# Graph network on one core: in the first layer's softmax-and-sum loop the carry of a group is closed one step later

**Trace summary.** How to read it: one execution, slowest core, us unless ns; L and a number is a source line. 1 busy time by engine, 2 the same in 40 slices (tenths; PEclk the granted TensorE clock), 3 DMA queues, 4 the chain that set the end, 5 groups by cost and what they waited for, 6 DMA issues and landing times.

```text
span 8083.8 us, 234952 instructions
## 1 busy us (share of the span) xinstructions
PE 6388.1 (79%) x80590; PEld 5474.3 (68%) x80590; DVE 6085.1 (75%) x21048; ACT 3465.6 (43%) x7642; POOL 5211.3 (64%) x5432
## 2 busy tenths in 40 slices
PE   3676666766666886888859999799979999687776
PEld 2566656665665664555538989698968898576665
DVE  9666665555556997888878888688868888599996
ACT  0222222222222333666645555455545555455553
POOL 1777777777774223777747777577757777476664
PEclk9755555556556787888879999899989999788887
DMA  1100002000001222222211111111111111112221
GB/s 56 60 2 2 2 12 26 16 16 16 16 16 43 49 48 57 39 39 38 38 24 30 29 29 29 25 29 29 29 25 29 29 29 29 39 36 36 36 35 33
DMA packets 492181, 242.77 MB, mean 30 GB/s; under 512 B 267378, under 2 KB 476392, under 8 KB 489255
## 3 DMA queue, kind: packets, MB, share of 16 engines
q1 hardware_dynamic: 318928, 149.99, 8.1%
q0 software_dynamic: 173184, 91.94, 7.7%
HBM read 170.73 MB, written 70.71 MB: 30 GB/s over the span
## 4 chain that ended last, share of the span: by engine, by line
PE 29%; DVE 21%; issue 18%; POOL 17%; DMA 7%; ACT 4%; SPq 2%; DVEq 2%; POOLq 0%; ACTq 0%
PE bank L1685 15%; POOL d_sorted L628 8%; POOL d_slots L628 7%; PE bank L1584 4%; DVE comb L1292 4%; DMA d_sorted<-row_st,pos_st 3%; PE bank L1550 3%; DVE comb L1316 2%; PE bank L1663 2%; DVE window L1333 2%; ACT conv L1824 2%; POOL comb L663 2%; DVE conv L1129 1%; DVE conv L1080 1%; DMA comb<-d_lo_a 1%
## 5 line engine op out<-in xcount | busy, mean ns | idle before, releaser
L653 POOL DMA_INDIRECT rows<-d_tab,idx_st x3321 | 3174.9, 956 | 1432.6 <-issue 885.0
L1897 ACT ACTIVATE conv<-bank 128x512 f32<-128x512 f32 x1476 | 1395.8, 1102 | 732.0 <-PE bank L1663 730.2
L1685 PE MATMUL bank<-comb 128*128 128x160 bf16 x16740 | 1234.5, 234 | 98.1 <-DVE comb L1316 65.5
L1685 PEld LDWEIGHTS bank<-comb 128*128 128x128 bf16 x16740 | 1161.0, 98 | 147.7 <-DVE comb L1316 94.9
L628 POOL DMA_INDIRECT d_sorted<-row_st,pos_st x984 | 943.6, 959 | 323.5 <-issue 289.4
L628 POOL DMA_INDIRECT d_slots<-pay_st,pos_st x784 | 758.6, 968 | 251.6 <-issue 249.2
L1477 PE MATMUL bank<-conv 128*128 128x25 f32 x3536 | 849.7, 365 | 0.0
L1477 PEld LDWEIGHTS bank<-conv 128*128 128x128 f32 x3536 | 810.3, 298 | 0.0
L1292 DVE TENSOR_SCALAR comb<-comb,colid 128x384 bf16<-128x384 f16 x1860 | 505.4, 335 | 372.7 <-PE bank L1685 366.6
L1663 PE MATMUL bank<-fill,conv 32*128 32x64 f32 x23616 | 742.9, 273 | 0.0
L1774 ACT ACTIVATE conv<-bank 128x1024 f32<-128x1024 bf16 x221 | 226.1, 1023 | 1156.7 <-PE bank L1450 1156.7
(11 more groups left out here) (332 smaller groups left out, 12756.1 us busy)
## 6 DMA issues: line engine op xcount, KB each, us to landing
rows<-d_tab,idx_st POOLq DMA_INDIRECT x3321
comb<-d_lo SPq DMA_DIRECT2D x372, 96.0 KB
d_sorted<-comb SPq DMA_DIRECT2D x16, 1107.0 KB
rows<-d_sorted SPq DMA_DIRECT2D x123, 144.0 KB, 2.2
d_blk<-conv SPq DMA_DIRECT2D x246, 66.0 KB
comb<-d_lo_a SPq DMA_DIRECT2D x248, 64.0 KB
d_sorted<-row_st,pos_st POOLq DMA_INDIRECT x984, 2.1
d_slots<-pay_st,pos_st POOLq DMA_INDIRECT x784, 2.1
```

The source lines that it names most:

```text
L653: pool.indirect_dma_start(out=rows[b][:, r * f:(r + 1) * f], out_offset=None, in_=D[f"tab{l}"], in_offset=bass.IndirectOffsetOnAxis(ap=idx ...
L1685: last = mm(spread_x[:, j, :, :], oh[:, k, j * P:(j + 1) * P], xparts[:, part, :, :].rearrange("p (a k) f -> p k a f", k=LO)[:, k, :, :], ...
L1897: last = cp(view[:, i, :, :, :], bank[4 + i][:, :].rearrange("p (j b k) -> p j b k", j=R, k=16), ACT.Copy)
```

**Old kernel.**

- median of 3 runs: 8086.25 us (8083.81 to 8087.51)
- profiled execution, its own time: 8085.65 us
- its span: 8083.8 us
- VectorE busy, whole span: 6085.1 us (75%)
- TensorE busy, whole span: 6388.1 us (79%)
- VectorE busy in 2700 to 2800 us (layer 0): 94.05 us of 100
- TensorE busy in the same stretch: 89.75 us of 100, mean granted clock 0.78
- groups whose weighted product (L1129) runs in 2700 to 3000 us: 67
- layer 0's numerator products (L1173), first and last start: 2535.9 and 3082.8 us, 123 of them

**Task.**

```python
def _L0_gnn_ref(h, edge_index, w, fc_w, fc_b, bias):
    hp = einsum('nf,hfo->hno', h, w)                 # 4 heads, 32 -> 32
    e = a_src[:, src] + a_dst[:, dst] + fc_b[0]      # one score per edge and head
    e = leaky_relu(e, negative_slope=0.2)
    seg_max = segment_max(e.T, src, num_segments=n)  # softmax over each node's edges
    e = exp(e - seg_max.T[:, src])
    seg_sum = segment_sum(e.T, src, num_segments=n)
    att = e / seg_sum.T[:, src]
    msg = att[:, :, None] * hp[:, dst, :]
    agg = vmap(lambda m: segment_sum(m, src, num_segments=n))(msg)
    return agg.mean(axis=0) + bias
```

**Change tried.** On VectorE, at step g of layer 0 `carry_num1` and `carry_num` now work on group g - 2, and no longer stand at the end of the step: the first goes between `less_max` and `carry_diff`, the second between `carry_diff` and `carry_clip`. `block_den` moves between `products` and `scores` of the next group. The last two groups are closed behind the loop. On TensorE, `outward` of group g - 2 stands first in step g, where `outward` of group g - 1 stood last. No operation is added or left out; no buffer is added.

```diff
@@ plain_body, VectorE
                 def plain_body(g, u, b, o, last=False):
+                    later = not (isinstance(g, int) and g == 1)
                     block_max(g, u)
                     carry_max(g - 1, 1 - u)
                     less_max(g, u)
+                    if later:
+                        carry_num1(g - 2, u)
                     carry_diff(g - 1, 1 - u)
+                    if later:
+                        carry_num(g - 2, u)
                     carry_clip(g - 1)
                     if not last:
                         products(g + 1, 1 - u, (b + 1) % RING, o + (b + 1) // RING)
+                    block_den(g)
+                    if not last:
                         scores(g + 1, 1 - u)
-                    block_den(g)
                     carry_den1(g - 1, 1 - u)
                     weighted(g, u, b)
                     carry_den(g - 1, 1 - u)
-                    carry_num1(g - 1, 1 - u)
-                    carry_num(g - 1, 1 - u)
...
-                if l:
-                    carry_num1(G - 2, 1)
-                    carry_num(G - 2, 1)
+                carry_num1(G - 2, 1)
+                carry_num(G - 2, 1)
                 carry_max(G - 1, 0)
@@ attention, TensorE
                 def body(g, u):
+                    if not (isinstance(g, int) and g == 1):
+                        outward(g - 2, u)
                     rescale(g - 1)
                     inward(g, u)
-                    outward(g - 1, 1 - u)
...
                     body(G - 1, 0)
+                    outward(G - 2, 1)
                     rescale(G - 1)
                     outward(G - 1, 0)
```

**Forecast.** The prediction took VectorE, 94% busy, as the limit: savings of 0.11 and 0.09 us less 0.11 for the clip's wait make 0.09 us a step, 11 us over 122 steps, hence 8075 us, range 8062 to 8090.

**After the run.** New time over old: 0.9982, so close to no change.

The changed kernel takes 8072.45 us (median of 20 runs, 8058.5 to 8085.06) against 8086.24 us (20 runs, 8078.18 to 8098.32): ratio 0.9982, 95% interval 0.9976 to 0.9989, so 13.8 us less by the medians (0.17%). The forecast was 8075 us.

The account below looks back on a forecast made before the run.

Parts of the forecast that it names:

- The bound: Layer 0 stretch: VectorE, busy 94%, is the limit at 4.29 us a stall-free step; TensorE's stream keeps its cyclic order.
- Dependent neighbours: VectorE carry: numerator scan between second difference and clip saves 0.11 us; separating numerator product from its scan saves 0.09.
- The clip behind the scan: VectorE carry: clip waits for the numerator scan's completion, 0.51 us instead of 0.40, giving back 0.11 us a step.
- The block sum of exponentials (`block_den`) between products and scores: VectorE: this move saves nothing; the denominator product waits for ScalarE's exponential, 0.76 us behind the clip's start.
- only gaps between dependent neighbours can be won: VectorE in layer 0: no operation goes, so nothing but these gaps can shrink; 0.09 us a step in sum.
- The wait for TensorE: Lower-clock steps: numerator product's 0.26 us lateness goes, the next block maximum waits for transposes instead; counted as equal.
- the danger that the prediction named against itself: Block maximum: new transpose wait 0.3 us longer in half of the steps, 18 us against 11 won, giving 8093 us.

**Why the prediction was right in size, and which steps of it missed.**

The main cause of the 13.8 us (0.17%) is the order on VectorE, the engine that is 94% busy in layer 0. With the product and scan of the numerator closed one step later and placed between operations of the carry that they don't depend on, the mean step of layer 0 went from 4.482 to 4.367 us, and 119 x 0.115 = 13.7 us. VectorE's order won 0.144 us a step, and longer waits took 0.03 back. Half of the 0.144 comes from gaps between neighbours that depend on each other; most of the other half from gaps at the turn of VectorE's loop, which the new order covers with long operations. With the carry moved alone and the block sum of exponentials in its old place the ratio was 0.9981 (interval 0.9971 to 0.9991) and an undisturbed step (TensorE doesn't hold it up, and VectorE's loop doesn't turn in it) took 4.22 us, as in the full change (0.9982, 4.22 us); with only that block sum moved the ratio was 0.9998 and the step 4.29 us. So the gain comes from the later carry.

Point by point:

- **The bound.** The prediction took TensorE's stream as unchanged and VectorE as the limit. The instruction counts are equal (80590 products, 21048 VectorE operations), and the stage shrank by 15.0 us, of which the 119 measured steps of VectorE give 13.7. VectorE was the limit in most steps, not in all: in the kernel before it waited at the numerator product for what TensorE and ScalarE had to deliver in 54 of these 119 steps (over 0.03 us each), and waits cost 0.13 us a step in the mean (4.482 against 4.352 us with half of TensorE's block sums left out).
- **Dependent neighbours.** The second difference used to be followed by the clip, which needs it, after 0.31 us; the scan now follows it after 0.20. The numerator product used to be followed by its scan after 0.29; an independent difference now follows after 0.20. Forecast gains 0.11 and 0.09, measured the same. The Trainium skill, "VectorE: DVE Perf Modes", section "The DRAIN you can't avoid", states that the next operation doesn't start until the pipeline of the one before is empty, but that one which isn't held (needn't let all earlier ones finish first) starts earlier; the trace agrees in that independent operations start 0.20 us apart where each record is 0.27 us long. The same section of the Trainium skill measures a chain of eight copies in which a semaphore behind each costs nothing extra. Here a wait on the neighbour does cost: 0.31 against 0.20 us behind a difference of 0.27 us, and the measurement decides.
- **The clip behind the scan.** The prediction charged 0.51 us for waiting until the scan is complete; it is 0.56 us, so this term takes back 0.16 and not 0.11. Small gains that weren't in the sum (0.11 to 0.08 us behind the block difference, 0.21 to 0.20 between the two differences) make up for 0.03 of that. An undisturbed step takes 4.22 us, where 4.20 was forecast: it won 0.07 us, not 0.09.
- **The block sum of exponentials (`block_den`) between products and scores.** Forecast to be worth nothing, since the denominator product waits for ScalarE's exponential 0.76 us behind the clip. Confirmed in both directions: 0.76 us with and without the swap on the changed kernel, 0.77 us with the swap alone on the old one.
- **A term that was not in the sum.** The prediction held that only gaps between dependent neighbours can be won. That step failed: nearly half of what VectorE won, 0.07 of 0.144 us a step, is something else. In the kernel before, every fourth step has longer gaps on VectorE, 28 or 29 times in the layer, in step with VectorE's loop of four steps and 29 turns: 0.46 instead of 0.31 us ahead of the clip and 0.47 instead of 0.40 ahead of the block maximum. These two, 0.05 us a step, are gone in the changed kernel; the rest of the 0.07 is the numerator product in held-up steps, whose scan used to follow after 0.33 instead of 0.29 us; the operation that follows it now starts after 0.20 us in those steps too. A third gap, 0.33 instead of 0.21 ahead of the products, stays. The timeline of the kernel before, one such step:

```profile
2809.95 0.48 DVE L1177 TENSOR_TENSOR_SCAN conv<-conv 128x128 f32<-128x128 f32 x1
2810.42 0.20 DVE L1107 TENSOR_REDUCE stat<-conv 128x4 f32<-128x32 f32 x1
...
2811.27 0.27 DVE L1151 TENSOR_TENSOR dd<-runmax 4x128 f32<-4x128 f32 x1
2811.73 0.28 DVE L1159 SCALAR_TENSOR_TENSOR dd<-dd,penr 4x128 f32<-4x128 f32 x1 [0.19 <-DVE dd L1151]
```

  What stands in these two gaps is work of VectorE's sequencer, the part that waits, branches and computes registers, and which the busy times leave out. The chain of the same stretch (DVEq is the sequencer, L1229 the loop, L1157 the wait of the clip for the numerator scan):

```profile
2810.04 0.06 DVEq L1229
...
2810.23 0.06 DVEq L1229
...
2810.34 0.04 DVEq L1106
...
2811.58 0.04 DVEq L1157
...
2811.67 0.02 DVEq L1158
```

  The record of L1157 comes 29 times, in these steps alone. In the changed kernel the same kinds of records come while a long operation runs: the branch (L1233) under the weighted product (L1129), and a register operation, now at the numerator product's wait (L1170), under the scan of the maximum (L1146):

```profile
L1233 DVEq COMPARE_BRANCH  x1: 56/56/56, 2815.8 to 2815.8; - x1
```

```profile
L1170 DVEq ALU_OP  x1: 40/40/40, 2817.3 to 2817.3; - x1
```

```profile
2815.58 1.20 DVE L1129 TENSOR_TENSOR conv<-rows,bank 128x1024 f32<-128x1024 f32 x1
...
2817.20 0.46 DVE L1146 TENSOR_TENSOR_SCAN runmax<-penr,runmax,bank 4x128 f32<-4x128 f32 x1
```

  That the gaps are the loop's turn is thus read from the sequencer's records; no run took the turns out.
- **The wait for TensorE.** The prediction counted the wait that goes (numerator product behind the rescale) and the one that comes (block maximum behind the transposes) as equal. In the kernels themselves this nearly held: the piece behind the denominator scan has a mean of 0.508 us before and 0.529 after, against 0.400 without a wait, and 0.007 more behind the block maximum, together 3.3 us lost over the layer. But it held as a balance of two changes that the prediction didn't name. The new wait is longer (in the steps that have one, 0.35 us against 0.25), and there are fewer of them, 45 of 119 steps against 54 (over 0.03 us each), while TensorE's granted clock in this stretch rose from 0.80 to 0.84. Why the clock rose isn't shown. The balance doesn't hold everywhere. With half of the block sums left out TensorE's granted clock was 0.50 through the whole layer; there the old order waited once in the layer, the new one in nearly every step, and the mean steps were 4.352 and 4.374 us: VectorE's 0.124 us was won and 0.146 us given back. So the danger that the prediction named against itself (a longer wait for the transposes, by 0.3 us in half of the steps, for 8093 us) is real, and in the measured kernel its extra part was 0.03 us a step and not 0.15.

That the total came so near is in part luck, since the misses went opposite ways: 0.09 us a step forecast; measured 0.07 from undisturbed steps, plus 0.07 in turns of the loop and held-up steps, less 0.03 in waits, is 0.115. Whole times also move by more than these misses in code that the change doesn't touch: the second attention layer was 5.5 us longer in the changed kernel's trace (964.7 against 959.2 us), with the same instructions.

What stays open: which part of the wait at the block maximum comes from the long block sums and which from the rescale that stands ahead of the transposes; and why, with half of the block sums left out, the new order took 14 us more in whole time than the old one when its layer 0 took only 2.8 more.

**What to carry to other kernels.**

On a saturated engine, put operations of another group between two that depend on each other; here each of two such places was worth 0.09 to 0.11 us, but only while the filled gap isn't in front of a wait for another engine, and less the wait for completion where the next operation must not start before the inserted one is done with a single buffer (here 0.16 us). Moving work to an earlier place in the step also takes it away from where it covered another chain: compare the length of the chain through the other engines with the work left to cover it, at the lower TensorE clock too (2.6 us against 2.5 us from the clip to the next block maximum, in the changed kernel with half of its block sums, at a granted clock of 0.50). Read medians for undisturbed steps and means for all: the difference between them held nearly half of what VectorE won. Look at the sequencer's records too: here the branch at the turn of a loop cost nothing under an operation of 1.20 us, and 0.07 us where it stood in front of a short one.

**What the runs showed of the hardware.**

Leaving half of TensorE's block sums out did not leave it with more room in proportion. In the kernel before, the granted clock fell from 0.80 to 0.50 over 500 us of layer 0 (1.2 GHz throughout), the eight products of a group that were left took 1.99 us, as long as sixteen do at the full clock (1.95 us), and TensorE was busy 450.74 us of 500, where the whole kernel has it busy 439.10. The Trainium skill, "TensorE: Matmul & The Clock Gate", Part 1, says that the array runs at 1.2 or 2.4 GHz, depending on how busy it has been; the granted clock of 0.50 here is the lower of these.
